# Graph network of four layers: third layer as one loop with scanned softmax, second-layer rows kept in record order

## What was changed

- In the node network, GpSimd puts the records by node first and loads them whole. It then gathers each record's own row of the L0 result (into `x_own`) as the tiles are stored, interleaved with the puts of the records by destination.
- In the relation layer VectorE adds the projected sums to `x_own` on chip. The 10,000 rows are stored densely in record order (`xc`), and only one tile of each four is put to `out`, without accumulation.
- L2 is one loop. It gathers its rows from `xc`, and projects with the features on the partitions and 500 records along the row. The maximum is a running one: a scan, with the falls of the maximum as factors of the sums' scans. Factors, weights and reciprocals of 8 heads are spread over 128 partitions by 16 small DMAs per group. Its rows go densely to a third part of `xc`; the other three tiles of each four of the second layer's rows are put to `out` here.
- L3 gathers from `xc`, adds the old row on chip and puts without accumulation.

```diff
@@ node_network, gpsimd
             pool.wait_ge(R.placed, 1)
-            over_groups(pool, R.NP, 2, 1, lambda q: R.put_by_dst(pool, q))
-            over_groups(pool, R.NT, 2, 0, lambda t: R.put_by_node(pool, t))
+            R.put_by_node(pool)
+            C.take(pool, rec_c, ROWS, NG)
+            per = R.NT * G // C.NT
+            for q in range(C.NT // G):
+                up_to = pool.value_load(C.need[TE - 1:TE, q * G + G - 1:q * G + G], min_val=1, max_val=NG)
+                pool.wait_ge(stored, up_to)
+                pool.sem_inc(taken, 1)
+                for j in range(G):
+                    i = q * G + j
+                    pool.indirect_dma_start(C.x_own[:, i, :], None, agg0[:, :], IOA(C.own[:, i:i + 1], 0),
+                                            bounds_check=N - 1, oob_is_err=False).then_inc(C.own_in, 16)
+                R.put_by_dst(pool, range(q * per, (q + 1) * per))
             R.end_by_dst(pool)
-            R.end_by_node(pool)
+            pool.wait_ge(C.own_in, 16 * C.NT)
...
@@ relation_layer, sync
+            for t in steps:
+                sp.wait_ge(rows_ready, t.g * 2 + 2)
+                sp.dma_start(rows_of(xc, t.g, G, TE), C.x_own[:, t.g * G:(t.g + 1) * G, :]).then_inc(kept, 16)
+            sp.wait_ge(kept, 16 * NG)
...
@@ relation_layer, gpsimd: body of before, then store and loop of after
-            def body(t):
-                pool.wait_ge(rows_ready, t.g * 2 + 4)
+            def store(t):
+                pool.wait_ge(rows_ready, t.g * 2 + 2)
                 pool.sem_inc(passed, 1)
-                for j in range(G):
-                    pool.indirect_dma_start(out[:, :], IOA(put_idx[:, t.slot(4), j:j + 1], 0),
-                                            rows[:, t.slot(2), j, :], None, bounds_check=N - 1, oob_is_err=False,
-                                            compute_op=ALU.add).then_inc(put[t.slot(4)], 16)
-                if t.ahead(4).exists():
-                    fetch(t.ahead(4))
-
-            for t in first:
+                i = t.g * G
+                pool.indirect_dma_start(out[:, :], IOA(C.put[:, i:i + 1], 0), C.x_own[:, i, :], None,
+                                        bounds_check=N - 1, oob_is_err=False).then_inc(put, 16)
+
+            for t in steps[0:RB]:
                 fetch(t)
-            groups(pool, body)
-            for k in range(4):
-                pool.wait_ge(put[k], 16 * G * (NG // 4 + 1))
+            for t in steps:
+                if t.ahead(RB).exists():
+                    fetch(t.ahead(RB))
+                store(t)
+            pool.wait_ge(put, 16 * NG)
...
@@ relation_layer, vector
+            def add_own(t):
+                for c in range(2):
+                    i = t.g * G + 2 * c
+                    dve.wait_ge(o_mm, t.g * 2 + c + 1)
+                    dve.tensor_tensor(C.x_own[:, i:i + 2, :], C.x_own[:, i:i + 2, :], p_o[c][:, :, :], ALU.add) \
+                       .then_inc(rows_ready, 1)
...
@@ attention_scores and above_run are removed; attention_layer is new: sync
+            for t in range(NG):
+                if t >= 2:
+                    store(t - 2)
+                sp.wait_ge(ex_ready, t + 1)
+                sp.wait_ge(run_ready, 2 * t + 2)
+                for k in range(NHEAD):
+                    at = k % HP * DH
+                    sp.dma_start(wide[at:at + DH, k // HP, :, :].rearrange("p a e -> p (a e)"),
+                                 pair_e[k:k + 1, :, :].rearrange("h a e -> h (a e)").unsqueeze(1).to_broadcast([1, DH, 2 * GE])) \
+                        .then_inc(wide_in, 16)
+                sp.wait_ge(rden_ready, t + 1)
+                sp.wait_ge(mean_ready, 2 * t)
+                for k in range(NHEAD):
+                    at = k % HP * DH
+                    sp.dma_start(wide_r[at:at + DH, k // HP, :], rden[k:k + 1, :].unsqueeze(1).to_broadcast([1, DH, GE])) \
+                        .then_inc(wide_r_in, 16)
+                if t + 1 < NG:
+                    load_spare(t + 1)
...
@@ attention_layer, gpsimd
+            def put_spare(t):
+                pool.wait_ge(spare_in, 32 * t + 32)
+                pool.sem_inc(passed, 1)
+                for k in range(2):
+                    for j in range(1, G):
+                        i = (2 * t + k) * G + j
+                        pool.indirect_dma_start(out[:, :], IOA(C.put[:, i:i + 1], 0), spare[:, k, j - 1, :], None,
+                                                bounds_check=N - 1, oob_is_err=False).then_inc(spare_put, 16)
...
+            for t in range(NG):
+                put_spare(t)
+                if t + 3 < NG:
+                    fetch_src(t + 3)
+                    fetch_dst(t + 3)
+            pool.wait_ge(spare_put, 16 * SPARE * NG)
...
@@ attention_layer, vector
+            def products(t):
+                for c in range(DC):
+                    dve.wait_ge(enc_ready, 2 * t + c + 1)
+                    dve.wait_ge(dst_mm, 2 * t + c + 1)
+                    dve.wait_ge(s_mm, t)
+                    dve.scalar_tensor_tensor(out=prod[:, c, :], in0=enc[:, c, :], scalar=a_dst[:, c:c + 1],
+                                             in1=p_dst[c][:, 0:GE], op0=ALU.add, op1=ALU.mult).then_inc(enc_scaled, 1)
+                for c in range(DC):
+                    dve.wait_ge(proj_kept, 2 * t + c + 1)
+                    dve.wait_ge(enc_scaled, 2 * t + c + 1)
+                    dve.scalar_tensor_tensor(out=prod[:, c, :], in0=proj[:, t % 2, c, :], scalar=a_src[:, c:c + 1],
+                                             in1=prod[:, c, :], op0=ALU.mult, op1=ALU.add).then_inc(prod_ready, 1)
+
+            def weigh(t):
+                b = t % 2
+                for c in range(DC):
+                    dve.wait_ge(wide_in, 16 * NHEAD * (t + 1))
+                    dve.wait_ge(run_ready, 2 * t + 2)
+                    dve.tensor_tensor(m[:, c, :], proj[:, b, c, :], wide[:, c, 1, :], ALU.mult).then_inc(m_ready, 1)
+                for c in range(DC):
+                    dve.wait_ge(m_ready, 2 * t + c + 1)
+                    dve.tensor_tensor_scan(run[:, b, c, :], wide[:, c, 0, :], m[:, c, :], run[:, 1 - b, c, GE - 1:GE],
+                                           ALU.mult, ALU.add).then_inc(run_ready, 1)
+                for c in range(DC):
+                    dve.wait_ge(wide_r_in, 16 * NHEAD * (t + 1))
+                    dve.wait_ge(back_mm, 2 * t)
+                    dve.wait_ge(run_ready, 2 * t + c + 3)
+                    dve.tensor_tensor(mean[:, c, :], run[:, b, c, :], wide_r[:, c, :], ALU.mult) \
+                       .then_inc(mean_ready, 1)
...
+            def softmax(t):
+                b = t % 2
+                dve.wait_ge(raw_ready, t + 1)
+                dve.wait_ge(pair_ready, t)
+                dve.scalar_tensor_tensor(out=score[:, :], in0=raw[:, :], scalar=0.2, in1=raw[:, :], op0=ALU.mult,
+                                         op1=ALU.max).then_inc(score_ready, 1)
+                dve.wait_ge(score_ready, t + 1)
+                dve.wait_ge(fence_ready, t + 1)
+                dve.wait_ge(most_ready, t + 1)
+                dve.tensor_copy(most[:, b, 0:1], most[:, 1 - b, GE:GE + 1])
+                dve.tensor_tensor_scan(most[:, b, 1:GE + 1], fence[:, b, :], score[:, :], most[:, 1 - b, GE:GE + 1],
+                                       ALU.add, ALU.max).then_inc(most_ready, 1)
+                dve.wait_ge(most_ready, t + 2)
+                dve.tensor_tensor(fall[:, :], most[:, b, 0:GE], fence[:, b, :], ALU.add).then_inc(fall_ready, 1)
+                dve.wait_ge(ex_ready, t)
+                dve.tensor_tensor(pair[:, 1, :], score[:, :], most[:, b, 1:GE + 1], ALU.subtract)
+                dve.wait_ge(fall_ready, t + 1)
+                dve.tensor_tensor(pair[:, 0, :], fall[:, :], most[:, b, 1:GE + 1], ALU.subtract) \
+                   .then_inc(pair_ready, 1)
+
+            def sums(t):
+                b = t % 2
+                dve.wait_ge(ex_ready, t + 1)
+                dve.wait_ge(den_ready, t + 1)
+                dve.tensor_tensor_scan(den[:, b, :], pair_e[:, 0, :], pair_e[:, 1, :], den[:, 1 - b, GE - 1:GE],
+                                       ALU.mult, ALU.add).then_inc(den_ready, 1)
+                dve.wait_ge(den_ready, t + 2)
+                dve.wait_ge(wide_r_in, 16 * NHEAD * t)
+                dve.tensor_scalar(rden[:, :], den[:, b, :], 1e-10, None, ALU.max).then_inc(den_held, 1)
+                dve.wait_ge(den_held, t + 1)
+                dve.reciprocal(rden[:, :], rden[:, :]).then_inc(rden_ready, 1)
...
+            for t in range(NG + 2):
+                if t >= 2:
+                    add_up(t - 2, 0)
+                if t < NG:
+                    products(t)
+                if t >= 2:
+                    add_up(t - 2, 1)
+                if 1 <= t <= NG:
+                    weigh(t - 1)
+                if t + 2 < NG:
+                    shift(t + 2)
+                if t < NG:
+                    softmax(t)
```

(289 more changed lines are left out.)

586 lines of the change are left out of this document (218 added, 368 removed).

## The computation

```python
x = x + mlp((1 + eps) * h + segment_sum(relu(h[src] + mlp(edge_attr_256)), dst))      # L0
w = alpha[edge_type]                                                                # L1, relation layer
s = h @ weight
x = x + segment_sum(w * s[src], dst) + segment_sum(w * s[dst], src) + bias
p = h @ W.T                                                                         # L2, 8 heads of 32
enc = relu(edge_attr_3 @ edge_W.T + edge_b)
a = leaky(sum(p[src] * a_src) + sum(p[dst] * a_dst) + sum(enc * p[dst]))            # per head
ex = exp(a - segment_max(a, dst)[dst])
x = x + segment_sum(p[src] * ex / segment_sum(ex, dst)[dst], dst) + bias
msg = (h @ W_fwd.T)[src] * a2[:, 0:1] + (h @ W_rev.T)[src] * a2[:, 1:2]             # L3, 4 heads of 64
ex = exp(leaky(msg @ attn.T) - max over all edges)
x = x + concat over heads of segment_sum(msg * ex / segment_sum(ex, dst)[dst], dst)
```

## Where the time went without the edit

| what | before |
|---|---|
| median of three runs | 1812.7 us (1810.97 to 1813.52) |
| the profiled execution's own time | 1814.58 us |
| its span, first to last instruction | 1812.1 us |
| busy PE / DVE / ACT / POOL | 1317.2 / 928.7 / 531.4 / 1048.0 us |
| mean granted TensorE clock | 0.805 |

### One profiled run, no edit

One profiled execution on the slowest core, in us unless ns is written; L12 is line 12 of the kernel. 1 busy time (PEld: TensorE's weight loads), 2 busy tenths in 40 slices (PEclk: granted clock), 3 DMA queues, 4 the chain that ended last, 5 costly groups with the idle time before them and its releaser, 6 DMA issues. The chain is left out here.

```text
span 1812.1 us, 19174 instructions
## 1 busy us (share of the span) xinstructions
PE 1317.2 (73%) x5238; PEld 958.7 (53%) x5238; DVE 928.7 (51%) x2616; ACT 531.4 (29%) x1095; POOL 1048.0 (58%) x790
## 2 busy tenths in 40 slices
PE   6967966999799999999565555542998935336652
PEld 3755744666566666666354444432565624335542
DVE  6848953444544444444254444423666596424563
ACT  2423332333233333333132222211434300036200
POOL 7328556873376555200168888887556018865387
PEclk8988987999899999999866777765778855557655
DMA  8974334544354444443234444343212004422044
GB/s 273 278 208 85 43 41 124 141 141 140 100 147 148 145 144 143 145 143 108 75 60 61 60 60 59 61 48 71 57 47 59 9 3 45 47 62 62 9 47 46
DMA packets 176485, 169.64 MB, mean 94 GB/s; under 512 B 111240, under 2 KB 137141, under 8 KB 176437
## 3 DMA queue, kind: packets, MB, share of 16 engines
q0 software_dynamic: 120832, 54.07, 19.5%
q1 hardware_dynamic: 47553, 107.89, 19.1%
q10 hardware_dynamic: 8051, 7.14, 1.3%
HBM read 84.12 MB, written 88.01 MB: 95 GB/s over the span
## 5 line engine op out<-in xcount | busy, mean ns | idle before, releaser
L1203 PE MATMUL nn_p_o<-nn_w,nn_hid 128*128 128x256 f32 x1248 | 282.0, 384 | 9.6 <-ACT nn_hid L1136 9.6
L1185 PE MATMUL nn_p_h<-nn_h_t,nn_w 128*128 128x512 f32 (+1 forms) x640 | 278.8, 589 | 0.9 <-DVE nn_h_t L1097 0.9
L1203 PEld LDWEIGHTS nn_p_o<-nn_w,nn_hid 128*128 128x128 f32 x1248 | 235.7, 191 | 48.6 <-issue 16.8
L2064 POOL DMA_INDIRECT out_x<-a_rows,a_idx x80 | 175.7, 2197 | 77.2 <-issue 76.0
L1185 PEld LDWEIGHTS nn_p_h<-nn_h_t,nn_w 128*128 128x128 f32 x640 | 121.4, 192 | 135.5 <-issue 133.2
L1304 POOL DMA_INDIRECT out_x<-rl_rows,rl_put_idx x80 | 159.5, 1993 | 28.3 <-issue 26.3
L1557 POOL DMA_INDIRECT as_x<-out_x,as_idx x80 | 112.4, 1405 | 64.0 <-issue 34.6
L625 POOL DMA_INDIRECT agg<-em_rows,em_put_idx x40 | 85.2, 2130 | 87.6 <-issue 81.1
L119 POOL DMA_DIRECT2D token<-ident x16 | 8.9, 562 | 214.7 <-POOLq L85 150.6
L1112 DVE TENSOR_TENSOR nn_x<-nn_x,nn_p_o 128x512 f32<-128x512 f32 x80 | 54.9, 687 | 146.0 <-PE nn_p_o L1203 141.8
L374 POOL DMA_INDIRECT rec_by_node<-rc_c_out,rc_c_idx x80 | 95.7, 1196 | 57.3 <-POOL rc_c_idx L368 28.0
(11 more groups left out here) (259 smaller groups left out, 2604.2 us busy)
## 6 DMA issues: line engine op xcount, KB each, us to landing
agg<-nn_x SPq DMA_DIRECT2D x5, 4000.0 KB, 50.7
nn_x<-in_x SPq DMA_DIRECT2D x39, 512.0 KB, 5.2
nn_agg<-agg SPq DMA_DIRECT2D x39, 512.0 KB, 6.8
x_by_node<-nn_x SPq DMA_DIRECT2D x39, 512.0 KB, 3.0
out_x<-nn_x SPq DMA_DIRECT2D x39, 512.0 KB, 7.4
em_ef_t<-in_edge_attr_t ACTq DMA_DIRECT2D x10, 500.0 KB, 9.6
rc_got<-node_table,rc_idx POOLq DMA_INDIRECT x80, 3.5
rec_by_node<-rc_c_out,rc_c_idx POOLq DMA_INDIRECT x80, 4.4
```

The costliest lines, as they stand in the source:

```text
L1185: mm = pe.matmul(p_h[k][:, 0:n], w1[:, c, k * P:(k + 1) * P], h_t[:, b, c, 0:n], start=(c == 0), stop=(c == DC - 1))
L1203: mm = pe.matmul(p_o[c][:, jj, :], hid[:, b, k, j * P:(j + 1) * P], w2[:, k, :], start=(k == 0), stop=(k == HC - 1))
L2064: pool.indirect_dma_start(out[:, :], IOA(idx[:, b, j:j + 1], 0), rows[:, b, j, :], None, bounds_check=N - 1, oob_is_err=False, compute_op= ...
```

## Measured

The kernel now needs 13.7% more time.

The changed kernel takes 2059.1 us (median of four runs, 2056.74 to 2064.01) against 1811.8 us; the ratio is 1.137, with a 95% interval of 1.134 to 1.140. It is slower by 247 us, where 149 us less were forecast.

The account below looks back on a forecast made before the run. GpSimd bounds the relation layer before; VectorE sets L3's pace after. From 1812.7 us: relation layer with node network -100, L2 -39, L3 -10, giving 1664 us, 8 times in 10 between 1600 and 1725.

Parts of the forecast that it names:

- the loop at 28.5 us a group: L2: estimated 28.5 us a group, plus 45 us to fill and drain, 330 us in all, 39 us less.
- is only partly overlapped: L2 loop: the chain of scores, exponents, sums, spreading DMAs and back, the reason given for 28.5 us a group.
- strongest case for a slower kernel: L2: each group waits out the whole chain at 45 us, 495 us for L2, 1829 us in all; slower: 0.04.
- the prediction had 330: L2: 330 us forecast where it took 369 us before, so 39 us less.
- filling and draining: L2 loop: 45 us to fill and drain, added to the groups' 28.5 us each.
- VectorE's own work: L2 loop: four scans of 1.24 us and about 17 operations of 0.35 to 1.3 us, 23 us a group.
- forecast -108: Relation layer: 20 groups, each 5.4 us shorter, as GpSimd keeps 20 of its 80 puts.
- forecast 10.3: Relation layer: 10.3 us a group, with VectorE waiting in each group for the projection of its own scan.
- forecast 8: Node network: the last gathers of own rows lengthen it by some 8 us.
- forecast 10: L3's sums: plain puts free GpSimd, VectorE sets the pace, 122 to 112 us, 10 us less.

## Afterwards

### Why the prediction was wrong

**The main cause.** The changed kernel is slower because the second attention layer spreads its softmax weights by DMAs that read one SBUF partition 32 times. The 4000-byte packets of such a DMA took a median of 2.11 us, where the same packets from 32 partitions took 0.28 us. A group's 1.02 MB of them took 37.8 us, and VectorE waited 350 us in ten groups for these copies and the smaller ones of the reciprocals. With the same DMAs reading 32 different partitions of a constant tile (the softmax left out of the result) the kernel took 1714.7 us. With the weights passed through DRAM and the whole computation kept it took 1716.6 us, against 2059.1 us.

**The step that failed: the loop at 28.5 us a group.** The prediction listed the spreading DMAs among the links of a chain that "is only partly overlapped" and gave them no price of their own. The trace of the kernel before has no DMA from one SBUF partition to many, so no row priced it, and this was passed over. Its own strongest case for a slower kernel had the right place (each group waits out the chain, the spreading DMAs included), but with 45 us a group, and it gave 0.04 to any slower kernel. A group read on VectorE's timeline took 66.8 us: 34 us of waits for the spreading on top of 33 us for all else.

The Trainium skill has what the estimate lacked. On its page "SBUF — State Buffer", section "Door 1: The DMA port swizzle", partitions 0 to 3 lie on one DMA port and reach 27.6 GB/s, partitions 4 to 7 on a second one, 16 ports in all. An estimate by that page, at its 27.2 GB/s a port: the 1.54 MB of copies of one group, read from one port after the other, take 56 us, more than all the compute of a group. The trace agrees: 1.02 MB in 37.8 us are 27.1 GB/s. The page tells it of transfers that span few partitions, and the same holds for one partition read many times.

**Not the number of small DMAs.** In the profile the issuing queue looks like a suspect: eight DMAs held it for 33 us, and the median issue took 4.1 us. With only their source changed the same eight took 5 us. So the queue was held by the slow packets ahead of it. Nor did fewer engines carry them: while a group's weights were copied, the 16 engines were 0.91 busy.

**Neighbouring partitions hinder each other.** With the eight heads on partitions 16 apart the kernel took 1841 us, and 4 apart 1823 us, against 2059 us on partitions 0 to 7. So on neighbouring partitions the heads in flight together shared a path. Packets in the order in which they start show how far it reaches: the first 16 of a group's second head took a median of 2.20 us on partition 1, right beside the first head on partition 0, and 0.155 us on partition 4 or 16. So partitions 0 and 1 share a path, and 0 and 4 don't. Even apart, a group's weights took 22 us, 45 GB/s, which is less than two paths of 27 GB/s. That fits engines that still gather on one or two heads at a time, but no run isolates it.

**The rest of the loop was also under-priced, by 40 us.** With no spreading at all the layer took 370 us, and the prediction had 330. A group takes 33.1 us instead of 28.5, which is 46 us in ten groups; filling and draining took a little less than assumed. VectorE's own work was priced right, 23.3 us a group (forecast 23), although the reciprocal of 8x500 takes 3.27 us, five times the 0.66 us of another 8x500 operation. What was short was the waiting: 9.8 us a group, where 28.5 us left 5.5. The longest wait, 6.4 us in eight of the ten groups, stands between the two halves of the product, where VectorE needs the next projection. The profile names no releaser there, but in one group (from 1231.6 us on, without spreading) TensorE's matmuls of that projection end 0.1 us before VectorE goes on. So the single loop by itself gains nothing on the two passes before, which took 365 us.

**What was right.** The relation layer fell from 331.7 to 233.8 us between first gathers (-97.9; forecast -108). Before, it was bound by GpSimd's 80 accumulating puts and 80 gathers, 15.7 us a group. After, VectorE's scans of neighbouring groups start 10.04 us apart on average (forecast 10.3); this pair, 10.64 us:

```profile
1007.00 2.38 DVE L1390 TENSOR_TENSOR_SCAN rl_run<-rl_same,rl_run,rl_p_t 128x500 f32<-128x500 f32 x2
...
1015.98 0.69 DVE L1369 TENSOR_TENSOR so_x_own<-so_x_own,rl_p_o 125x512 f32<-125x512 f32 x1 [2.05 <-PE rl_p_o L1458]
1016.59 1.13 DVE L1361 TENSOR_SCALAR rl_h<-rl_h,so_rec 125x256 f32<-125x256 f32 x4
1017.64 2.39 DVE L1390 TENSOR_TENSOR_SCAN rl_run<-rl_same,rl_run,rl_p_t 128x500 f32<-128x500 f32 x2
```

VectorE now waits for the projection of its own scan, as argued (14 times, 27.8 us in all). Up to the relation layer's first gather the kernel took 4.9 us more (forecast 8; 5.4 to 11.5 us in the five runs in which only the second attention layer was changed again). The fourth layer fell by 16.5 us (forecast 10), with puts of 1.55 us where they took 2.20, and VectorE waited 8.9 us for puts there instead of 30.9. These parts are why the changed kernel with only the source of the spreading moved is faster than the kernel before.

### What to carry to other kernels

DMAs that copied one SBUF partition to many had the rate of one partition's path here, though 16 engines carried them. So count the bytes of such a DMA, copies included, against some 27 GB/s, and read from many partitions or pass the row through DRAM if that is longer than the work beside it. A high DMA share with a low rate in the same slices (0.72 with 63 GB/s) was the sign of it, and an issuing queue that looks slow may only stand behind slow packets. A new kind of transfer that no row of the profile prices belongs in the range, or as a rival with a real chance, not under "partly overlapped".

### What was not expected of the hardware

- 4000-byte packets from one SBUF partition took a median of 2.11 us with the 16 engines 0.91 busy, and 0.28 us from 32 partitions. From one DRAM row, also read 32 times, they took 0.24 us.
- While the copies of one head's partition were under way, the first packets of the next head were as slow on the neighbouring partition (2.20 us) and quick 4 or 16 partitions away (0.155 us).
- Storing 8 rows to DRAM and spreading them from there cost 2 us of the kernel's time against reading 32 SBUF partitions (1716.6 and 1714.7 us, one run each), and 5 us of the layer's (376.0 and 370.7 us).
- VectorE's reciprocal of 8x500 fp32 took 3.27 us, while a subtraction of that shape took 0.66 us and a scan 1.24 us.
